# The last layer on column halves of the PE array, with two image rows stored from each partition

## The edit

A quad still has four channels, in two pairs. The two channels of a pair go to the two column halves of the array: the even rows of both images are computed first (64 columns each, output partitions 0 to 63 and 64 to 127), then the odd rows, into the next 128 elements of the same bank. So a quad has 40 matmuls with 64 stationary columns and 128 streamed ones in place of 20 with 128 and 128, and a partition holds two image rows of one channel side by side. ScalarE and VectorE take a pair in one instruction of 128x256 in place of two of 128x128. The shift is kept a second time, with the channel of each half on its partitions. The store of a slot becomes two DMAs, one for each half of the partitions, whose pieces in DRAM are two rows (1024 B) in place of one (512 B).

```diff
--- before.py
+++ after.py
@@ -1413,8 +1413,9 @@
         stack.append(layer1)
         wide = sb("wide", [P, 2, CG, 2, W], f16)
         zin = sb("zin", [P, 2, H, 2, CG], f16)
-        mixed_out = sb("mixed_out", [P, 2, CG, W])
+        mixed_out = sb("mixed_out", [P, 2, CG // 2, 2, W])
         shift = sb("shift", [P, B, C])
+        shift_by_half = sb("shift_by_half", [P, B, C // 2])
         wsum = sb("wsum", [P, C])
         wsum_in = sb("wsum_in", [PIECES, C])
         bias_row = sb("bias_row", [P, C])
@@ -1471,11 +1472,14 @@
                 with pool.Fori(0, B // 2) as i:
                     for s in range(2):
                         pool.wait_ge(quad_out, 3 + (g * B + i * 2 + s) * QUADS + QUADS)
-                        pool.dma_start(out[bass.ds(i * 2 + s, 1), bass.ds(g * CG, CG), :, :].rearrange("b c h w -> h (b c) w"),
-                                       mixed_out[:, s, :, :]).then_inc(stored, 16)
-                        pool.wait_ge(stored, (g * B + i * 2 + s + 1) * 16)
+                        dst = out[bass.ds(i * 2 + s, 1), bass.ds(g * CG, CG), :, :]\
+                            .rearrange("b (n k) (p r) w -> k p (b n) (r w)", k=2, r=2)
+                        for half in range(2):
+                            pool.dma_start(dst[half], mixed_out[half * H // 2:(half + 1) * H // 2, s, :, :, :]
+                                           .rearrange("p n r w -> p n (r w)")).then_inc(stored, 16)
+                        pool.wait_ge(stored, (g * B + i * 2 + s + 1) * 32)
                         pool.sem_inc(out_free, 1)
-            pool.wait_ge(stored, 16 * CGROUPS * B)
+            pool.wait_ge(stored, 32 * CGROUPS * B)
 
         @block1.tensor
         def _(pe):
@@ -1494,37 +1498,41 @@
                             pe.wait_ge(z_in[s], (gp * B + gs_ * (B // 2) + i + 1) * 16)
                             for q in range(QUADS):
                                 pe.wait_ge(quad_out, step * QUADS + q + 1)
-                                for k in range(QUAD):
-                                    c = q * QUAD + k
-                                    z_hi, z_lo = zin[:, s, :, 0, c], zin[:, s, :, 1, c]
-                                    w_hi, w_lo = wide[:, gs_, c, 0, ::-1], wide[:, gs_, c, 1, ::-1]
-                                    conv = psum[q % 3][:, k * W:(k + 1) * W]
-                                    res = psum[3 + q % 3][:, k * W:(k + 1) * W]
-                                    nc.tensor.matmul(conv, z_hi, w_hi, start=True, stop=False, skip_group_check=True)
-                                    nc.tensor.matmul(conv, z_hi, w_lo, start=False, stop=False, skip_group_check=True)
-                                    nc.tensor.matmul(res, z_hi, ident16[:, :], start=True, stop=False, skip_group_check=True)
-                                    nc.tensor.matmul(conv, z_lo, w_hi, start=False, stop=True, skip_group_check=True)
-                                    last = nc.tensor.matmul(res, z_lo, ident16[:, :], start=False, stop=True,
-                                                            skip_group_check=True)
+                                for pair in range(QUAD // 2):
+                                    for r in range(2):
+                                        at = (pair * 2 + r) * W
+                                        for z_low, w_low in ((0, 0), (0, 1), (0, None), (1, 0), (1, None)):
+                                            for half in range(2):
+                                                c = q * QUAD + pair * 2 + half
+                                                rows_of = slice(half * H // 2, (half + 1) * H // 2)
+                                                z = zin[:, s, r::2, z_low, c]
+                                                if w_low is None:
+                                                    last = nc.tensor.matmul(psum[3 + q % 3][rows_of, at:at + W], z, ident16[:, :],
+                                                                            start=not z_low, stop=bool(z_low), skip_group_check=True)
+                                                else:
+                                                    last = nc.tensor.matmul(psum[q % 3][rows_of, at:at + W], z,
+                                                                            wide[:, gs_, c, w_low, ::-1], start=not (z_low or w_low),
+                                                                            stop=bool(z_low), skip_group_check=True)
                                 last.then_inc(quad_full, 1)
 
         @block1.scalar
         def _(act):
-            act.wait_ge(shift_step, 1 + 3 * B)
+            act.wait_ge(shift_step, 1 + 3 * B + 2)
             with act.Fori(0, CGROUPS) as g:
                 with act.Fori(0, B // 2) as i:
                     for s in range(2):
                         step = g * B + i * 2 + s
                         act.wait_ge(out_free, step + 1)
                         sd = t_sd[:, bass.ds(i * 2 + s, 1), :].rearrange("p a g -> p (a g)")[:, bass.ds(g * (CG // GC), CG // GC)]
-                        sh = shift[:, bass.ds(i * 2 + s, 1), :].rearrange("p a c -> p (a c)")[:, bass.ds(g * CG, CG)]
+                        sh = shift_by_half[:, bass.ds(i * 2 + s, 1), :].rearrange("p a c -> p (a c)")[:, bass.ds(g * (CG // 2), CG // 2)]
                         for q in range(QUADS):
                             act.wait_ge(quad_full, step * QUADS + 2 * QUADS + q + 1)
-                            for k in range(QUAD):
-                                c = q * QUAD + k
-                                last = nc.scalar.activation(mixed_out[:, s, c, :], psum[3 + q % 3][:, k * W:(k + 1) * W],
-                                                            ACT.Identity, scale=sd[:, c // GC:c // GC + 1],
-                                                            bias=sh[:, c:c + 1])
+                            for pair in range(QUAD // 2):
+                                n = q * QUAD // 2 + pair
+                                last = nc.scalar.activation(mixed_out[:, s, n, :, :].rearrange("p r w -> p (r w)"),
+                                                            psum[3 + q % 3][:, pair * 2 * W:(pair + 1) * 2 * W],
+                                                            ACT.Identity, scale=sd[:, 2 * n // GC:2 * n // GC + 1],
+                                                            bias=sh[:, n:n + 1])
                             last.then_inc(shifted, 1)
 
         @block1.vector
@@ -1546,6 +1554,11 @@
                 nc.vector.tensor_tensor(row, wide_row(t_mean), row, ALU.subtract).then_inc(shift_step, 1)
                 dve.wait_ge(shift_step, 3 + 3 * b)
                 nc.vector.tensor_tensor(shift[:, b, :], shift[:, b, :], bias_row[:, :], ALU.add).then_inc(shift_step, 1)
+            dve.wait_ge(shift_step, 1 + 3 * B)
+            for half in range(2):
+                at = slice(half * H // 2, (half + 1) * H // 2)
+                nc.vector.tensor_copy(shift_by_half[at, :, :],
+                                      shift[at, :, :].rearrange("p b (n k) -> p b n k", k=2)[:, :, :, half]).then_inc(shift_step, 1)
             with dve.Fori(0, CGROUPS) as g:
                 with dve.Fori(0, B // 2) as i:
                     for s in range(2):
@@ -1553,10 +1566,11 @@
                         sc = t_s1[:, bass.ds(i * 2 + s, 1), :].rearrange("p a g -> p (a g)")[:, bass.ds(g * (CG // GC), CG // GC)]
                         for q in range(QUADS):
                             dve.wait_ge(shifted, step * QUADS + q + 1)
-                            for k in range(QUAD):
-                                c = q * QUAD + k
-                                last = nc.vector.scalar_tensor_tensor(mixed_out[:, s, c, :], psum[q % 3][:, k * W:(k + 1) * W],
-                                                                      sc[:, c // GC:c // GC + 1], mixed_out[:, s, c, :],
+                            for pair in range(QUAD // 2):
+                                n = q * QUAD // 2 + pair
+                                held_out = mixed_out[:, s, n, :, :].rearrange("p r w -> p (r w)")
+                                last = nc.vector.scalar_tensor_tensor(held_out, psum[q % 3][:, pair * 2 * W:(pair + 1) * 2 * W],
+                                                                      sc[:, 2 * n // GC:2 * n // GC + 1], held_out,
                                                                       ALU.mult, ALU.add)
                             last.then_inc(quad_out, 1)
```

## The program it belongs to

```python
def _L1_conv_ref(X, weights, bias):            # X: (8, 192, 128, 128)
    X_cat = jnp.concatenate([X, X[:, :, :, :-1]], axis=-1)
    target_width = X_cat.shape[2]              # 128
    idx = jnp.arange(target_width) * P // target_width      # P = 16
    kernel = weights[:, :, :, idx]             # one row of 128 taps per channel
    out = lax.conv_general_dilated(X_cat, kernel, window_strides=(1, 1),
                                   padding='VALID', feature_group_count=C, ...)
    return out + bias[None, :, None, None]

x = x + _L0_conv_ref(_gn(x), ...)      # layer 0
x = x + _L1_conv_ref(_gn(x), ...)      # layer 1; _gn: group norm, 32 groups of 6 channels
```

## The kernel as it stood

| | before |
|---|---|
| median of 3 runs | 6359.53 us |
| the profiled execution, its own time | 6368.87 us |
| its span in the trace | 6367.2 us |
| TensorE busy over the span | 5732.3 us (90%) |
| VectorE, ScalarE, GpSimd busy | 61%, 47%, 26% |
| layer 1, from 5663 us to the end | 704 us, 64 steps of 11.0 us |

### Profiler output for the unedited kernel

The page is one execution under the profiler, slowest core; times in us unless marked ns, Lnnn a source line. Parts: engine busy times, 40 slices in busy tenths (PEclk is TensorE's granted clock), DMA queues, the critical chain, the costliest instruction groups (busy, mean ns, idle before and its releaser), DMA issues. The chain is left out here.

```text
span 6367.2 us, 224452 instructions
## 1 busy us (share of the span) xinstructions
PE 5732.3 (90%) x87058; PEld 4823.7 (76%) x87058; DVE 3866.4 (61%) x7960; ACT 2988.3 (47%) x6260; POOL 1672.5 (26%) x1698
## 2 busy tenths in 40 slices
PE   0899999998999899998999899989999999978877
PEld 0677878787887778777878787878878787867777
DVE  6555665566556755566556655665556654556655
ACT  0443444344444444344434444444434443457777
POOL 7001620064005600362016300550036102631111
PEclk8999999999999999999999999999999999988999
DMA  5786778777886789668867797668866884569998
GB/s 150 194 212 170 211 190 212 181 210 179 217 214 174 191 205 219 174 184 196 218 176 203 183 218 200 189 181 212 218 170 185 206 219 140 159 208 299 300 301 273
DMA packets 1067259, 1295.54 MB, mean 203 GB/s; under 512 B 109616, under 2 KB 875776, under 8 KB 1036032
## 3 DMA queue, kind: packets, MB, share of 16 engines
q1 hardware_dynamic: 1041152, 1187.92, 70.9%
q0 software_dynamic: 25600, 100.67, 5.4%
HBM read 774.16 MB, written 514.22 MB: 202 GB/s over the span
## 5 line engine op out<-in xcount | busy, mean ns | idle before, releaser
L841 PE MATMUL bank<-bands,space 128*128 128x96 f16 x57024 | 2626.1, 208 | 153.2 <-DMA space<-y_scratch 56.7
L841 PEld LDWEIGHTS bank<-bands,space 128*128 128x128 f16 x57024 | 2538.5, 99 | 251.8 <-issue 122.6
L1164 DVE TENSOR_TENSOR space<-bank,space 128x512 f16<-128x512 f32 (+1 forms) x1280 | 881.3, 689 | 652.5 <-ACT space L675 651.6
L675 ACT ACTIVATE space<-bank 128x512 f16<-128x512 f32 (+1 forms) x1280 | 768.0, 600 | 872.9 <-PE bank L831 509.3
L1178 DVE TENSOR_TENSOR rows_sp<-bank,rows_sp 128x384 f16<-128x384 f32 x1056 | 572.1, 556 | 724.7 <-ACT rows_sp L691 717.6
L691 ACT ACTIVATE rows_sp<-bank 128x384 f16<-128x384 f32 x1056 | 511.1, 491 | 1046.4 <-PE bank L841 1042.2
L585 POOL MEMSET space<- 128x16 f16 (+2 forms) x32 | 3.5, 168 | 3179.7 <-DVE m L1247 3148.5
L831 PE MATMUL bank<-xa_hi,w 128*128 (+3 forms) x2560 | 775.1, 385 | 65.2 <-issue 34.4
L831 PE MATMUL bank<-xb,w 128*128 (+3 forms) x2560 | 767.5, 382 | 0.5 <-issue 0.5
L618 POOL TENSOR_TENSOR sq<-space 128x384 f32<-128x384 f32 x512 | 423.5, 827 | 818.1 <-ACT space L709 770.9
L1525 ACT ACTIVATE mixed_out<-bank,shift,t_sd 128x128 f32<-128x128 f32 x1536 | 555.2, 476 | 171.4 <-PE bank L1507 114.7
(11 more groups left out here) (149 smaller groups left out, 8233.5 us busy)
## 6 DMA issues: line engine op xcount, KB each, us to landing
space<-y_scratch SPq DMA_DIRECT2D x176, 1560.0 KB, 7.6
y_scratch<-space SPq DMA_DIRECT2D x768, 260.0 KB, 8.6
space<-yv_scratch SPq DMA_DIRECT2D x176, 780.0 KB, 4.4
stage<-in_x SPq DMA_DIRECT2D x480, 256.0 KB, 4.6
zin<-z_scratch SPq DMA_DIRECT2D x64, 1536.0 KB, 7.9
out<-mixed_out POOLq DMA_DIRECT2D x64, 1536.0 KB, 9.0
z_scratch<-space SPq DMA_DIRECT2D x168, 576.0 KB, 5.2
stage<-in_x SPq DMA_DIRECT2D x736, 128.0 KB, 5.0
```

The source lines that it names most:

```text
L675: nc.scalar.activation(ystage[0:m, buf, :, 0, 1:1 + W], rows(bank[0:m, :]), ACT.Copy).then_inc(y_hi, 1)
L841: last = nc.tensor.matmul(bank[:, i * BAND:(i + 1) * BAND], tile[:, g_in + i, y_low, dx:dx + W], bands[:, w_low, g_band + i, dx, :], start ...
L1164: nc.vector.tensor_tensor(ystage[0:m, buf, :, 1, 1:1 + W], rows(bank[0:m, :]), ystage[0:m, buf, :, 0, 1:1 + W], ALU.subtract).then_inc(y_s ...
```

## On the chip

The edit cost 2.9% of the run time.

The kernel after takes 6538.46 us (median of 4 runs, 6535.3 to 6563.16); the kernel before took 6361.35 us in its 4 runs beside them (6355.46 to 6366.03). The ratio is 1.0287, 95% interval 1.0261 to 1.0314: 177 us slower. The forecast was 6290 us.

What follows compares the result with a forecast made beforehand. It took GpSimd's store chain (10.4 of 11.0 us) to bound each of layer 1's 64 steps; earlier landing less a second issue gave 9.9 us a step, 64 x 1.1 = 70 us, so 6290 us, 8 in 10 between 6220 and 6400.

Steps and rivals of the forecast that it cites:

- The store paces a step before: Layer 1: GpSimd issues a store in 1.42 us, then waits 9.0 us for it to land, 10.4 of a step's 11.0 us.
- a step of 9.9 us: Layer 1: the step was to fall from 11.0 to about 9.9 us, the store chain from 10.4 to about 9.5 us.
- A pair of half-width matmuls costs about what one full-width matmul costs now: TensorE in layer 1: column halves run side by side, so 240 matmuls a step stay under 9.9 us.
- The strongest way to the other side: TensorE in layer 1: halves do not overlap, 240 x 0.066 = 15.8 us a step, 307 us slower; slower in all 0.25.
- The partial overlap: TensorE in layer 1: 0.1 us a pair, 12 us a step, costing some 64 us; slower in all 0.25.
- The store's 1024 B pieces land in 7.7 us in place of 9.0: Store of layer 1: with pieces doubled to 1024 B, its landing comes near the load's, about 7.7 us.
- the load's 7.7 us: Layer 1 before: the load of the same 1536 KB, in long pieces, lands in 7.7 us beside the store.
- ScalarE's instructions become half as many at 0.45 us: ScalarE in layer 1: 24 instructions a step at 0.36 us, 8.7 us, become 12 at 0.45 us, 5.4 us.
- the 70 us of my sum: Layer 1: the whole forecast gain, 64 steps each 1.1 us shorter, 70 us.

## Afterwards

### Why the prediction was wrong

The main cause of the 177 us: TensorE's weight loads, which became slower as such when they were cut to half the width. The image is read as the stationary operand with its elements spaced in the partition. Before, one load of 128 columns at 96 B cost 0.065 us (with contiguous elements the same matmuls came 0.056 us apart). The change asks for a load of 64 columns at 192 B in each half of the array. The two halves load side by side, but each load takes 0.111 us, and its stream of 128 columns, 0.053 us, hides behind it. With contiguous elements and all else as in the change, a pair of matmuls took 0.055 us. 120 pairs at 0.111 us are 13.3 us a step against 120 x 0.065 = 7.8 us; the step was 11.1 us, and it became 13.8 us: TensorE, 97% busy, took over as the bound. With the full-width matmuls put back in the changed kernel it took 1.0042 of the kernel before in place of 1.0287.

Step by step:

- **The store paces a step before** (issue and landing, 10.4 of 11.0 us). This held in part. In the same 550 us from which that wait was read, GpSimd's idle time ended at the landing of its store 16 times, and more often at VectorE's last quad:

```profile
POOL out L1474 <- DVE mixed_out L1558: 254.2, 26, 11.2
```

The forecast also left out the DMA engines. They were 92% busy, so by my estimate the transfers of a step of 11.1 us took 0.92 x 11.1 = 10.2 us of them: a step of 9.9 us did not fit unless a byte became cheaper. Where TensorE was quick enough (the old matmuls, 32 columns a half, or contiguous weights), load and store set the pace: layer 1 took 750 to 755 us with the new store and 703 us with the old one, the DMA engines 93 to 95% busy. Which of the two sets that pace, the wait for the store or the work of the DMA engines, no run separates.

- **A pair of half-width matmuls costs about what one full-width matmul costs now.** This is the step that failed and turned the sign: 0.111 us against 0.066 us (0.065 us over a longer stretch). The overlap it hoped for was there. The halves stream side by side: with 32 stationary columns a half, a pair took 0.056 us at full clock and 0.106 us at half, the time of one stream. They load side by side too: with the five matmuls of one half put before the five of the other, the trace has a load in both halves every 0.11 us, and where the last loads of one half are left alone they still come 0.11 us apart. What I left out was the price of the load itself. I counted matmuls and streamed columns, and put the load at nothing, though the trace of before gave a sign of it: the 0.065 us between two matmuls was more than the 0.056 us at which they came with contiguous weights and the 0.053 us in which 128 columns stream at 2.4 GHz.
- **The strongest way to the other side: every matmul still costs 0.066 us, 6667 us.** It had the right direction and the wrong mechanism: it was described as halves that do not overlap, and they do. The size was too big as well, 0.132 us a pair against 0.111 us. At the old spacing of 96 B a pair cost 0.127 us and the kernel took 6639.62 us, 284 us over the one before, near the price of this rival, but by luck: the cause is the slow load. The partial overlap, 0.1 us a pair and 64 us, was nearer in price and has the same fault. I gave slower a chance of 0.25, and my range ended at 6400 us, below both.
- **The store's 1024 B pieces land in 7.7 us in place of 9.0.** Wrong, and not only in size. With the old matmuls and the wide instructions, the new store landed after 8.7 us where the old one took 9.5, but the load beside it went from 8.4 to 10.0 us, and a stored MB took 57.9 us of a DMA engine in place of 54.0. With TensorE out of the way the new store makes the kernel slower: 1.0042 (1.0025 to 1.0058) with it, 0.9978 (0.9959 to 0.9996) without it, all else equal. I had taken the load's 7.7 us as the price of long pieces, but the load differs from the store in direction, in queue and in its reading side as well. Whether the loss comes from the pieces or from the two DMAs of 64 partitions was not separated and stays open.
- **ScalarE's instructions become half as many at 0.45 us.** In the changed kernel they measured 391.7/768 = 0.51 us, 6.1 us a step in place of the 5.4 us I expected and the 8.7 us of before. The wide instructions alone made the kernel 0.2% faster (0.9978). So this part was worth some 14 us (2 to 26 by the interval), of the 70 us of my sum.

With the measured terms the sum comes out: 120 x 0.111 = 13.3 us of TensorE and some 0.5 us more a step, most of it TensorE's idle time (24 us of 870), make 13.8 us. Over the 63 steps between the first and the last store that is 869 us in place of 698, 171 of the 176 us by which the layer is longer in the trace.

On the load, the Trainium skill ("TensorE: Matmul & The Clock Gate", section "LDWEIGHTS (loading the stationary operand)") puts it at the number of columns over 1.2 GHz, which makes an estimate of 53 ns for 64 columns. The contiguous 64 columns, at most 55 ns, agree with that; the spaced ones, 111 ns at 192 B and 127 ns at 96 B, take twice as long, and there the measurement decides. The same page (section on the weight-path modes) says that the fast weight load is taken when there are 128 weights and the type is not FP32, and "TensorEngine Tiling (Array Packing)", section "Restrictions", that column tiling disables it. The traces agree: at 96 B a load of 128 columns in the whole array took 65 ns, and one of 64 columns in a half 127 ns. Whether the smaller number of columns or the split of the array makes it slow, no run here separates.

### What to carry to other kernels

Split a matmul over column halves only after pricing the weight loads: the halves load and stream side by side, and still a half-width load with spaced elements can take longer than the full-width one that it replaces. When the distance between two matmuls is longer than the streamed columns over the clock, the weight load may already set it; contiguous stationary elements show whether it does. Look for the place in a trace where one unit works alone before calling two of them serial: a pair every 0.11 us looked like two loads of 0.055 us in a line. And do not price a longer store piece from a load of the same size: time the store by itself.

### What the runs showed of the hardware

The cost of one weight load by width and spacing, from the distance of the matmuls (f16, 128 partitions, granted clock 1.00). Below 128 columns it is the load of one half, with the other half loading beside it; that they do not take turns was seen at 192 B only. "At most" stands where the stream of 128 columns set the distance:

| stationary columns | spacing | us for a load |
|---|---|---|
| 128 | 96 B | 0.065 |
| 128 | contiguous | at most 0.056 |
| 64 | 96 B | 0.127 |
| 64 | 192 B | 0.111 |
| 64 | contiguous | at most 0.055 |
| 32 | 192 B | at most 0.056 |

That 192 B is quicker than 96 B was a surprise that no run here explains. The load does not follow the granted clock: with 64 streamed columns the clock was at 0.50 all through the layer, and a pair still took 0.111 us, as at 1.00. A stream of 64 columns lasts 0.053 us at that clock, so the load hid it.
